# Moving the transposes of the exponentials behind the second projection in a two-layer graph convolution

### What does this kernel compute?

```python
def layer(h, params):
    wl, b_l, ws, b_s, wr, b_r, g, beta = params
    u = jnp.einsum('bid,bjd->bij', h, h) / temper
    a = jax.nn.softmax(u, axis=-1)
    delta = a * adjacency_matrix
    attn = delta / (jnp.sum(delta, axis=-1, keepdims=True) + 1e-10)
    hl = h @ wl.T + b_l
    hs = h @ ws.T + b_s
    hr = h @ wr.T + b_r
    diag_a = jnp.diagonal(attn, axis1=1, axis2=2)
    ctx = jnp.einsum('bij,bjd->bid', attn * upper, hl) + diag_a[..., None] * hs + jnp.einsum('bij,bjd->bid', attn * lower, hr)
    mean = ctx.mean(-1, keepdims=True)
    var = ctx.var(-1, keepdims=True)
    o = (ctx - mean) / jnp.sqrt(var + LN_EPS) * g + beta
    return (jax.nn.relu(o), None)
out, _ = jax.lax.scan(layer, hidden_state, (Wl, bl, Ws, bs, Wr, br, ln_w, ln_b))
...
x = _layernorm(x + _L1_gnn_ref(x, adj, ...), axis=-1)
```

### Which lines change?

In the visits of layer 1 the two transposes of the exponentials are issued behind the second projection instead of behind the first.

```diff
                 scores(v)
                 project(0, it, l, p, v)
+                project(1, it, l, p, v)
                 if l:
                     transpose_exps(it, l, p, v)
-                project(1, it, l, p, v)
                 project(2, it, l, p, v)
                 project(3, it, l, p, v)
                 if has_next:
```

### Where does the old version spend its time?

The page is one execution under the profiler, slowest core; times in us unless marked ns, Lnnn a source line. Parts: engine busy times, 40 slices in busy tenths (PEclk is TensorE's granted clock), DMA queues, the critical chain, the costliest instruction groups (busy, mean ns, idle before and its releaser), DMA issues. The chain is left out here.

```text
span 2992.8 us, 67557 instructions
## 1 busy us (share of the span) xinstructions
PE 2874.5 (96%) x21632; PEld 2775.5 (93%) x21632; DVE 2390.2 (80%) x5894; ACT 1932.6 (65%) x4979; POOL 1455.9 (49%) x1442
## 2 busy tenths in 40 slices
PE   8999999999997999999999996999999997999997
PEld 7999999999996999999999996898998996999997
DVE  6777877877877787887887886788788786899998
ACT  4444444444444667677676674888888886777776
POOL 1323323323322554554554552556556554677776
PEclk9999999999998999999999997999999998999998
DMA  4011011010012011011011011111111111121211
GB/s 139 29 47 37 28 51 33 28 54 30 28 55 78 27 38 35 26 37 35 26 37 35 26 36 36 57 49 48 38 49 42 44 49 49 53 74 61 74 61 57
DMA packets 124270, 137.39 MB, mean 46 GB/s; under 512 B 8113, under 2 KB 124081, under 8 KB 124209
## 3 DMA queue, kind: packets, MB, share of 16 engines
q1 hardware_dynamic: 124208, 136.62, 14.6%
HBM read 82.06 MB, written 54.53 MB: 46 GB/s over the span
## 5 line engine op out<-in xcount | busy, mean ns | idle before, releaser
L150 PE MATMUL g_pj<-g_w_hi,g_h_hi 128*128 128x384 f32 x2112 | 732.6, 347 | 1.9 <-DVE g_v_lo L1167 0.9
L150 PE MATMUL g_pj<-g_w_hi,g_h_lo 128*128 128x384 f32 x2112 | 712.5, 337 | 0.0
L150 PE MATMUL g_pj<-g_w_lo,g_h_hi 128*128 128x384 f32 x2112 | 484.6, 337 | 0.0
L150 PEld LDWEIGHTS g_pj<-g_w_hi,g_h_hi 128*128 128x128 f32 x2112 | 397.6, 188 | 4.2 <-issue 1.7
L150 PEld LDWEIGHTS g_pj<-g_w_hi,g_h_lo 128*128 128x128 f32 x2112 | 397.8, 188 | 0.0
L150 PEld LDWEIGHTS g_pj<-g_w_lo,g_h_hi 128*128 128x128 f32 x2112 | 379.1, 187 | 0.0
L954 POOL TENSOR_TENSOR g_own<-g_vself,g_bself 128x384 f32<-128x384 f32 x192 | 193.1, 1011 | 232.0 <-ACT g_bself L1021 162.0
L1614 ACT ACTIVATE mh_e_s<-mh_a_s,mh_nb 128x128 f32<-128x128 f32 x768 | 297.1, 393 | 1.8 <-DVE mh_nb L1704 1.8
L150 PE MATMUL g_pj<-g_h_hi,g_w_hi 128*128 128x256 f32 x1152 | 288.8, 280 | 1.8 <-ACT g_h_hi L407 1.8
L150 PE MATMUL g_pj<-g_h_hi,g_w_lo 128*128 128x256 f32 x1152 | 288.9, 280 | 0.0
L1015 ACT ACTIVATE g_v_hi<-g_pj 128x384 fp32r<-128x384 f32 x384 | 184.2, 484 | 117.2 <-PE g_pj L150 116.9
(11 more groups left out here) (191 smaller groups left out, 8209.2 us busy)
## 6 DMA issues: line engine op xcount, KB each, us to landing
x<-o SPq DMA_DIRECT2D x96, 384.0 KB, 2.8
xin<-x SPq DMA_DIRECT2D x96, 384.0 KB, 3.5
xin<-in_x SPq DMA_DIRECT2D x32, 384.0 KB, 3.6
out_x<-o SPq DMA_DIRECT2D x32, 384.0 KB, 2.8
adjin<-in_adj SPq DMA_DIRECT2D x64, 128.0 KB, 3.2
adjin<-adj_t SPq DMA_DIRECT2D x64, 128.0 KB, 3.1
adj_t<-g_adj_t SPq DMA_DIRECT2D x32, 128.0 KB, 1.8
raw<-in_L_gnn_W_left SPq DMA_DIRECT2D x3, 576.0 KB, 4.7
```

The costliest lines, as they stand in the source:

```text
L150: last = pe.matmul(out, a, b, start=(first and i == 0), stop=(close and i == len(products) - 1))
```

### How fast was the old version?

| what | value |
|---|---|
| time, median of 3 runs | 2993.74 us (2992.24 to 2993.89) |
| profiled execution | 2994.61 us, span 2992.8 us |
| TensorE matmul busy, whole span | 2874.5 us (96%) |
| VectorE / ScalarE / GpSimd busy, whole span | 80% / 65% / 49% |
| the stretch 1000 to 1815 us, inside the two-layer convolution | TensorE busy 810.30 of 815 us, granted clock 1.00 |
| the same stretch, other engines | VectorE 654.71, ScalarE 563.17, GpSimd 425.79 us |
| the transposes of the exponentials | 64 (two in each of 32 visits), 965.6 to 1813.8 us |

### What happened to the run time?

Run time went up by 0.76%.

The kernel became slower: 3015.78 us median (3014.77 to 3017.01, 4 runs) against 2993.66 us, a ratio of 1.0076 with a 95% interval of 1.006 to 1.0092, that is 22.1 us more. The forecast was 3010.5 us (3001 to 3020).

The account below looks back on a forecast made before the run. The prediction took TensorE to bound the second layer; 16 iterations x (0.95 + 0.1) us, the regained wait already counted, gave 17 us more: 3010.5 us, 8 times in 10 between 3001 and 3020, slower by over 0.2% at 0.85.

Parts of the forecast that it names:

- TensorE bounds the stage, so each stall counts in full: Second layer of the two-layer graph convolution: TensorE busy 810 of 815 us; whatever makes it wait adds to the end.
- A wait of 0.32 us ahead of the transposes in each visit of layer 1 comes back, 10 us at most: Before the transposes, which could start at 1410.05 instead of 1410.37: 0.32 us regained in each of 32 visits, 10 us at most.
- The third visit's normed rows, which TensorE transposes for the next visit, arrive too late: Third visit: rows end near 1416.25, their transposes start near 1416.35, 0.95 us later than before, regained wait already counted.
- The fourth visit loses 0.1 us, because its fifth projection just waits for VectorE's second low half, and everything later has over a microsecond to spare: Fourth visit: a 1.25 us delay just reaches the fifth projection through VectorE's second low half, costing 0 to 0.2 us.
- The sum: Over 16 iterations, 0.95 us per third visit plus 0.1 us per fourth: 17 us more.

### Why the prediction came close, and which step it missed

An iteration has four visits, the first two of layer 0 and the last two of layer 1; only the third and the fourth have the moved transposes. By the norm of a visit is meant what the engines do for it one visit later: GpSimd's power, VectorE's shift, ScalarE's normed rows.

**The main cause.** Moving the transposes behind the second projection makes the masked attention of layer 1 start 1.2 us later (5.36 us after the visit's scores instead of 4.16 in the third visit, 5.44 instead of 4.23 in the fourth), and on GpSimd and ScalarE the previous visit's norm stands behind that attention in program order. TensorE fills this stage almost without a gap (810 of 815 us), so what the late norm makes it wait is added to the end. It is the order, not the late transposes as such: with GpSimd's power and, on ScalarE, the copies of the first two projections (their high halves) and the normed rows taken ahead of the attention, the same move made the kernel 9.3 us faster than before (2984.1 us against 2993.37) instead of 22.1 us slower.

**TensorE bounds the stage, so each stall counts in full.** Right. The lost 0.83, 0.57 and 0.07 us of the third, first and second visits add up to 22.9 us, about 1 us of which is not lost in the first and last iterations; the measured difference is 22.1 us.

**A wait of 0.32 us ahead of the transposes in each visit of layer 1 comes back, 10 us at most.** Right as a bound. With the same orders on the other engines, the kernel with the transposes moved took 2984.1 us and the kernel without 2993.38 us, 9.3 us apart. In the two traces the third visits regained 0.31 us and the fourth only 0.14, 7 us in all; the intervals of the two times, 0.1% to either side, leave room for that. In the changed kernel itself this gain is hidden in the third visit's stall and paid away in the fourth.

**The third visit's normed rows, which TensorE transposes for the next visit, arrive too late.** Right in kind, a little large: 0.95 us were forecast and 0.83 us were lost, as the rows came 1.20 us later and not 1.3. With the move in that visit alone the kernel took 3006.51 us, 12.9 us more than before. The forecast named GpSimd's order only. ScalarE's copy of the attention, which ended at 1426.00, held the rows nearly as long as the shift that comes of GpSimd's power, which ended at 1426.19: with GpSimd's power ahead of the attention the third visit still took 14.79 us, against 15.04 with the whole change and 14.21 before, and only with the rows ahead on ScalarE too did it come to 13.96. The Trainium skill's page "PSUM — Partial Sum Buffer", section "Engine vs sequencer instructions", says that the queues of ScalarE, VectorE and GpSimd are strictly first in, first out. The trace agrees: with only the power taken ahead, the rows' inputs were ready at 1424.00 and the rows began at 1425.18, behind a copy that had waited 0.92 us for GpSimd.

**The fourth visit loses 0.1 us, because its fifth projection just waits for VectorE's second low half, and everything later has over a microsecond to spare.** The first half was nearly right (14.21 us before, 14.20 after: the wait is there, and the regained wait pays for it); the second half is the step that failed. It looked for a consumer of the normed rows inside the fourth visit and found only the fifth projection. In the fourth visit the rows go through GpSimd's scale and shift to VectorE's residual, which closes VectorE's visit and had already waited 0.20 us in the kernel before, so it had no slack. Its lateness made VectorE begin the next iteration 1.21 us late; the slack up to the fifth projection of that visit was 0.80 us (a low half ending at 1442.97, its bank overwritten at 1443.77). That leaves 0.41 us; the projection started 0.46 us later, and with the small waits behind it each first visit lost 0.57 us and the second 0.07 us, 9.6 us in all. With the move in the fourth visit alone the kernel took 8.4 us more, and its first visits 14.15 us instead of 13.57. No run moved the residual by itself, but with GpSimd's power alone taken ahead it came another 0.24 us later, and the first visits grew by another 0.23.

**The sum.** The forecast rise was 17 us. The missed term of 9.6 us was partly made up by two that were too large, 0.12 us in each third visit and 0.1 us in each fourth, 3.5 us together. That the total came within 5.3 us is in this part luck.

### What carries over to other kernels?

When one step is issued later to spare an engine a wait, follow every engine that consumes its result and ask what stands behind that step in their queues, also across the visit's end: a residual that closes one visit opens the next one late. Move the items behind the late step ahead of it on all engines that hold them; here turning the order on GpSimd alone handed the wait to ScalarE, and the kernel still took 3015.02 us. Compare lengths of like stages over all iterations before explaining a total: here it showed that two fifths of the loss (9.6 of 22.9 us) lay in visits whose own order the change did not touch.

### What did the runs show of the hardware?

VectorE instructions that read two SBUF tiles were stretched while GpSimd read SBUF tiles. When the masked attention came to run beside VectorE's diagonal (with GpSimd's power and ScalarE's normed rows taken ahead of the attention's steps), one diagonal step took 0.84 us instead of 0.29 and ended just behind the attention, which ended at 1414.90:

```profile
1413.45 1.45 POOL L932 TENSOR_TENSOR g_au<-g_e_t,g_masks 128x256 f32<-128x256 f32 x2
...
1414.21 0.84 DVE L1166 CUSTOM_DVE_ANT_0 g_junk<-g_e_s,g_masks 128x128 f32<-128x128 f32 x1
...
1414.98 0.28 DVE L1166 CUSTOM_DVE_ANT_0 g_junk<-g_e_s,g_masks 128x128 f32<-128x128 f32 x1
```

In the fastest kernel (2984.1 us, the first two high halves taken ahead too) VectorE's low half of the attention took 1.93 us in a fourth visit, where it took 0.68 in the kernel before, beside a GpSimd multiplication from 1425.35 to 1427.21:

```profile
1425.35 1.86 POOL L940 TENSOR_TENSOR g_t<-g_tn,g_g_row 128x768 f32<-128x768 f32 x1 [0.62 <-ACT g_tn L1056]
...
1425.83 1.93 DVE L1174 TENSOR_TENSOR g_a_lo<-g_au,g_a_hi 128x512 fp32r<-128x512 f32 x1 [0.46 <-ACT g_a_hi L1050]
```

The Trainium skill's page "SBUF — State Buffer", section "SBUF: two separate sides", says that a VectorE instruction with two SBUF inputs and a GpSimd instruction that reads SBUF exclude each other for the whole instruction. The trace agrees: 1.93 us is about the rest of the multiplication, 1.38 us, and the instruction's own 0.68. Low halves of a projection, which read one PSUM and one SBUF tile, were not stretched: in the changed kernel two took 1.02 us from 1443.11, beside GpSimd's multiplication of the same kind (1442.78 to 1444.68), and two took 1.02 us from 1427.94, with GpSimd idle.

No run took this stretching away by itself, so what it costs the kernel was not measured. In the fourth visits of the fastest kernel TensorE's weight loads for the product stood idle for up to 0.3 us and went on just behind the stretched low half's end (at 1427.83, the half ending at 1427.76); the profile names no releaser there.
